# Another order for VectorE in the routing, rows turned block by block, and a branch ahead of a wait

**Profiler page.** The page is one execution under the profiler, slowest core; times in us unless marked ns, Lnnn a source line. Parts: engine busy times, 40 slices in busy tenths (PEclk is TensorE's granted clock), DMA queues, the critical chain, the costliest instruction groups (busy, mean ns, idle before and its releaser), DMA issues. The chain is left out here.

```text
span 1041.2 us, 21125 instructions
## 1 busy us (share of the span) xinstructions
PE 943.6 (91%) x7748; PEld 616.8 (59%) x7749; DVE 652.2 (63%) x1272; ACT 539.3 (52%) x857; POOL 143.6 (14%) x166
## 2 busy tenths in 40 slices
PE   5898988499999999999999999999999959975796
PEld 4444534267766666766776767677664438862453
DVE  5376786265666556566556665665666776677773
ACT  3655687155665545555556655654654213234674
POOL 0000000202102101210111210112016810002000
PEclk9989988799999999999999999999999979997999
DMA  8770633657885765776668776857887510000001
GB/s 290 247 234 1 232 131 132 199 159 240 263 263 182 244 194 189 242 260 195 217 213 255 228 252 211 252 201 233 260 240 230 162 47 1 1 0 1 1 21 61
DMA packets 164882, 181.76 MB, mean 175 GB/s; under 512 B 54609, under 2 KB 132433, under 8 KB 164850
## 3 DMA queue, kind: packets, MB, share of 16 engines
q1 hardware_dynamic: 152338, 147.35, 43.5%
q0 software_dynamic: 9808, 32.12, 9.7%
q10 hardware_dynamic: 2704, 1.87, 0.6%
HBM read 155.09 MB, written 14.68 MB: 163 GB/s over the span
## 5 line engine op out<-in xcount | busy, mean ns | idle before, releaser
L1083 DVE SCALAR_TENSOR_TENSOR w_lo<-raw_first,w_hi 128x1024 f16<-128x1024 f32 x144 | 172.6, 1223 | 82.4 <-ACT w_hi L577 80.6
L844 PE MATMUL pa<-x,w_hi 128*128 128x256 f16 (+2 forms) x576 | 172.5, 299 | 22.7 <-issue 13.3
L845 PE MATMUL pa<-x,w_hi 128*128 128x256 f16 (+2 forms) x576 | 172.3, 299 | 0.0
L846 PE MATMUL pa<-x,w_lo 128*128 128x256 f16 (+2 forms) x576 | 172.3, 299 | 0.0
L844 PE MATMUL pb<-x,w_hi 128*128 128x256 f16 (+2 forms) x576 | 170.9, 297 | 0.0
L845 PE MATMUL pb<-x,w_hi 128*128 128x256 f16 (+2 forms) x576 | 170.7, 296 | 0.0
L846 PE MATMUL pb<-x,w_lo 128*128 128x256 f16 (+2 forms) x576 | 170.6, 296 | 0.0
L577 ACT ACTIVATE w_hi<-raw_first 128x1024 f16<-128x1024 f32 x144 | 147.8, 1049 | 0.0
L585 ACT CAST early<-between 128x320 f16<-128x320 f32 (+1 forms) x144 | 68.4, 475 | 147.0 <-DVE between L1088 143.9
L1083 DVE SCALAR_TENSOR_TENSOR w_lo<-raw_last,w_hi 128x1024 f16<-128x1024 f32 x72 | 88.2, 1225 | 82.8 <-ACT w_hi L577 82.8
L1093 DVE TENSOR_TENSOR early<-between,early 128x320 f16<-128x320 f32 (+1 forms) x144 | 74.1, 515 | 74.8 <-ACT early L585 74.7
(11 more groups left out here) (272 smaller groups left out, 1621.2 us busy)
## 6 DMA issues: line engine op xcount, KB each, us to landing
raw_first<-in_gate_up SPq DMA_DIRECT2D x96, 512.0 KB, 4.8
raw_last<-in_gate_up SPq DMA_DIRECT2D x32, 512.0 KB
raw_first<-in_down SPq DMA_DIRECT2D x32, 512.0 KB, 4.3
raw_last<-in_down SPq DMA_DIRECT2D x32, 512.0 KB
chunks<-in_f SPq DMA_DIRECT2D x16, 704.0 KB, 5.9
slot_y<-chunks POOLq DMA_DIRECT2D x16, 512.0 KB, 3.2
chunks<-in_f SPq DMA_DIRECT2D x6, 768.0 KB, 4.6
raw_first<-in_sgate SPq DMA_DIRECT2D x6, 512.0 KB, 6.4
```

Source lines behind the costliest of these rows:

```text
L844: T.matmul(out, hi_a, hi_b, start=first, stop=False, **flags)
L845: T.matmul(out, hi_a, lo_b, start=False, stop=False, **flags)
L846: return T.matmul(out, lo_a, hi_b, start=False, stop=last, **flags)
L1083: V.scalar_tensor_tensor(w_lo[:, j % RING, c], raw[j % RING][:, c], W_SCALE, w_hi[:, j % RING, c], ALU.mult, ALU.subtract).then_inc(split_ ...
```

**Starting point.**

| what | before |
|---|---|
| median of 3 runs | 1042.9 us |
| span of the profiled execution | 1041.2 us |
| TensorE busy over the span | 943.6 us (91%) |
| VectorE busy over the span | 652.2 us (63%) |
| ScalarE busy over the span | 539.3 us (52%) |
| TensorE busy and granted clock, 133.2 to 143.2 us | 5.99 of 10 us, 0.93 |
| the same, 143.2 to 150 us | 6.79 of 6.8 us, 0.60 |
| the same, 155 to 160 us | 2.17 of 5 us, 0.89 |
| the same, 160 to 165 us | 5.00 of 5 us, 0.50 |
| the same, 185 to 190, 190 to 195 and 195 to 200 us | 1.30, 0.00 and 0.37 of 5 us |
| the same, 200 to 250 us | 50.00 of 50 us, 0.97 |
| TensorE's waits over 204 to 815 us (the experts) | 5.1 us in all, 16 times, longest 0.3 us |

**Computes.**

```python
x = _rmsnorm(hidden_states, ln_weight).reshape(-1, H)        # 1024 x 512
logits = x @ router_weight                                   # 1024 x 16
probs = jax.nn.softmax(logits, axis=-1)
top_vals, top_idx = jax.lax.top_k(probs, TOP_K)
aff = jnp.zeros((T, E), x.dtype).at[jnp.arange(T)[:, None], top_idx].set(top_vals)
gu = jnp.einsum('th,ehi->eti', x, gate_up_proj)              # 16 x 512 x 2048
gate, up = jnp.split(gu, 2, axis=-1)
h = jax.nn.silu(gate) * up
expert_out = jnp.einsum('eti,eih->eth', h, down_proj)        # 16 x 1024 x 512
routed = jnp.einsum('te,eth->th', aff, expert_out)
sh = jax.nn.silu(x @ shared_gate_w) * (x @ shared_up_w)
shared = sh @ shared_down_w
return (routed + shared).reshape(B, S, H)
```

**Patch.** VectorE's program for unit 0 and the routing stands in another order: `hidden(0, 4)` comes ahead of `number`, `hidden(0, 5)` ahead of `place`, both halves of `lo(0, 4)` ahead of `find_places`, `hidden(0, 7)` ahead of the second half of the marks, and the copy of the lists ahead of the first two `lo` of unit 1. ScalarE's order is changed to fit. Rows have one semaphore for each block of 128, and SyncE turns a block when that block is there; the first gather reads its indices from the lists themselves. TensorE's branch on an expert's size stands ahead of the wait for its rows.

```diff
-        rows_in = sem("rows_in")
+        rows_in = [sem(f"rows_in{j}") for j in range(UNIT_COLS)]
...
-                    sp.wait_ge(rows_in, U * (16 * len(ROUTED)))
-                    sp.nop(nofuse=True)
                     for j, w in enumerate(ROUTED):
+                        sp.wait_ge(rows_in[j], U * 16)
+                        sp.nop(nofuse=True)
                         turn_rows(j, rows16[0:w, j, :], w)
...
-            def gather(u):
-
-                pool.wait_ge(turned_in, u * (16 * len(ROUTED)))
-                pool.nop(nofuse=True)
-                nc.gpsimd.tensor_copy(slot_ids[:, :], lists[:, bass.ds(u * UNIT_COLS, UNIT_COLS)]).then_inc(ids_ready, 1)
-                pool.wait_ge(ids_ready, u + 1)
-                pool.nop(nofuse=True)
+            def gather_rows(ids):
                 for j, w in enumerate(ROUTED):
                     pool.indirect_dma_start(
                         out=rows16[0:w, j, :], out_offset=None, in_=io["tokens"],
-                        in_offset=bass.IndirectOffsetOnAxis(ap=slot_ids[0:w, j:j + 1], axis=0)).then_inc(rows_in, 16)
+                        in_offset=bass.IndirectOffsetOnAxis(ap=ids[0:w, j:j + 1], axis=0)).then_inc(rows_in[j], 16)
+
+            def gather_next(u):
+
+                pool.wait_ge(turned_in, (u + 1) * (16 * len(ROUTED)))
+                pool.nop(nofuse=True)
+                nc.gpsimd.tensor_copy(slot_ids[:, :], lists[:, bass.ds((u + 1) * UNIT_COLS, UNIT_COLS)]).then_inc(ids_ready, 1)
+                pool.wait_ge(ids_ready, u + 1)
+                pool.nop(nofuse=True)
+                gather_rows(slot_ids)
...
-            gather(0)
+            gather_rows(lists)
             n = rounds_of(pool)
             with pool.Fori(0, n * EXPERTS) as u:
-                gather(u + 1)
+                gather_next(u)
                 store(u)
...
             silu(0, 5, HALF)
+            hi(0, 4, 1)
             make_ternary(6)
+            silu(0, 6, HALF)
             hidden_high(0, 5, HALF)
-            hi(0, 4, 1)
-            silu(0, 6, HALF)
+            hi(0, 5, 0)
             make_ternary(7)
+            silu(0, 7, HALF)
+            hi(0, 5, 1)
             hidden_high(0, 6, HALF)
-            hi(0, 5, 0)
-            silu(0, 7, HALF)
+            hidden_high(0, 7, HALF)
             make_ternary(8)
-            hidden_high(0, 7, HALF)
-            hi(0, 5, 1)
...
             with pe.Fori(0, n * EXPERTS) as u:
-                pe.wait_ge(turned_in, (u + 1) * (16 * len(ROUTED)))
                 few = pe.value_load(narrow[0:1, bass.ds(u, 1)], min_val=0, max_val=1)
                 with pe.If(few > 0):
+                    pe.wait_ge(turned_in, (u + 1) * (16 * len(ROUTED)))
+                    pe.nop(nofuse=True)
                     unit(u + 1, tiles_of(NARROW))
                 with pe.Else():
+                    pe.wait_ge(turned_in, (u + 1) * (16 * len(ROUTED)))
+                    pe.nop(nofuse=True)
                     unit(u + 1, ROUTED)
...
-            def hidden(U, m, n):
+            def hidden(U, m, n, first_unit=False):
                 dve.wait_ge(silu_ready, U * FH + m + 1)
+                if first_unit and m >= 2:
+                    dve.wait_ge(h_ready, m - 1)
...
             lo(0, 3, 1)
+            hidden(0, 4, HALF, first_unit=True)
             number()
-            hidden(0, 4, HALF)
+            hidden_low(0, 4, HALF)
+            hidden(0, 5, HALF, first_unit=True)
             place()
-            hidden_low(0, 4, HALF)
             z_low(6)
             z_low(7)
             lo(0, 4, 0)
+            lo(0, 4, 1)
             find_places()
-            hidden(0, 5, HALF)
+            hidden(0, 6, HALF, first_unit=True)
+            hidden_low(0, 5, HALF)
             mark(0)
-            hidden_low(0, 5, HALF)
-            lo(0, 4, 1)
-            hidden(0, 6, HALF)
+            hidden(0, 7, HALF, first_unit=True)
             mark(1)
             hidden_low(0, 6, HALF)
             lo(0, 5, 0)
-            hidden(0, 7, HALF)
             hidden_low(0, 7, HALF)
             lo(0, 5, 1)
-            lo(1, 0, 0)
-            lo(1, 0, 1)
             dve.wait_ge(list_summed, 1)
             V.tensor_copy(lists[:, :], list_ps).then_inc(listed, 1)
-            for j, half in HALVES[2:AHEAD]:
+            for j, half in HALVES[0:AHEAD]:
                 lo(1, j, half)
```

More of the change, by code:

```diff
@@ L475, in _ @@
             pool.wait_ge(listed, 1)
-            gather(0)
+            gather_rows(lists)
             n = rounds_of(pool)
             with pool.Fori(0, n * EXPERTS) as u:
-                gather(u + 1)
+                gather_next(u)
                 store(u)
-            pool.wait_ge(rows_in, n * (EXPERTS * 48) + 48)
-            pool.nop(nofuse=True)
+            for j in range(UNIT_COLS):
+                pool.wait_ge(rows_in[j], n * (EXPERTS * 16) + 16)
+                pool.nop(nofuse=True)
             with pool.If(n < 2):
@@ L1281, in _ @@
             lo(0, 1, 1)
-            hidden(0, 0, HALF)
+            hidden(0, 0, HALF, first_unit=True)
             z_low(0)
@@ L1286, in _ @@
             lo(0, 2, 0)
-            hidden(0, 1, HALF)
+            hidden(0, 1, HALF, first_unit=True)
             z_low(2)
@@ L1291, in _ @@
             lo(0, 2, 1)
-            hidden(0, 2, HALF)
+            hidden(0, 2, HALF, first_unit=True)
             choose()
@@ L1296, in _ @@
             affinities()
-            hidden(0, 3, HALF)
+            hidden(0, 3, HALF, first_unit=True)
             z_low(4)
```

**Effect.** The kernel now needs 1.2% less time.

The changed kernel took 1029.77 us, the median of 4 runs (1026.66 to 1031.51), beside 1042.31 us (1039.56 to 1045.14, 4 runs) for the kernel before. The ratio is 0.9878, with a 95% interval of 0.9853 to 0.9903: 12.7 us less by the ratio (0.0122 of 1042.3), 10.1 to 15.3 by its interval. The profiled execution's span went from 1041.2 to 1029.0 us.

What follows compares the result with a forecast made beforehand. The prediction took TensorE's start on the first expert as the bound: 185.5 instead of 199.63 us, 14 us earlier, with all TensorE work behind it shifting along, gave 1028.5 us, range 1024 to 1034.

Steps and rivals of the forecast that it cites:

- What set the end: TensorE's first expert: starts at 184 to 188, say 185.5 us, instead of 199.63, 14 us earlier; all behind shifts along.
- The branch: TensorE ahead of the first expert: the branch and its code, up to 5 us, overlap the wait for turned tokens.
- strongest contrary case: VectorE's reordered queue delays marks; early branching refetches code in 16 units at 0.5 us or more; 1047; slower 0.03.
- The copy of the lists: VectorE: the list copy, at 180.02 us behind two w_lo, now follows the list sums, near 172.5 us.
- The order of unit 0: Gate and up end near 150, not 157 us; marks still about 167; sums wait some 5, end 172, not 176.
- slow clock behind the wait of 2.8 us: TensorE in unit 0: after the w_lo wait its clock was near 0.5, some 3 us lost.
- Turned tokens: Ahead of the first expert: only the last transpose follows the last rows; tokens are turned near 183 us.
- index copy: Ahead of the first gather: the copy of its indices, 1.07 us, is gone.
- What was given back: Behind the first expert's start: all work is TensorE's and shifts along with the 14 us.

Runs made afterwards that it cites:

- late copy: Changed kernel with two w_lo of the first expert put back ahead of VectorE's copy of the lists: 1031.63 us, ratio 0.9901.

**Why the prediction was right.**

I predicted 1028.5 us, between 1024 and 1034, and the kernel took 1029.8.

**What set the end.** I held that TensorE's start on the first expert, which waits for its gathered and turned tokens, carries the whole gain, that it comes 14 us earlier, and that all behind it shifts along. The traces have it 14.1 us earlier, counted from the slot counts, and the span 12.2 us shorter. The main cause of the measured 12.7 us is that two waits in the chain from the lists to the first expert are gone: VectorE's copy of the lists stood behind two weight splits of the next unit, which wait for ScalarE, and came 4.1 us after the sums; and TensorE needed 5.5 us from the last turned token to its first product. With these two parts alone on the kernel before, it took 1032.27 us beside 1041.88 (ratio 0.9897, 0.9866 to 0.9928), which is 10.7 us of the 12.7; the ratio of the whole change is 0.9878.

**The branch.** I said that branch and code, up to 5 us, would overlap the wait. They did: 0.18 us from token to product instead of 5.47. With the branch put back behind the wait it was 6.7 us and the ratio 0.9931; with only the register load ahead of the wait it was still 5.4 us, so the branch and the code behind it are what costs. In each of the five traces with the branch behind the wait, one packet of instructions is moved in between, and the product comes 1.7 us after its end. In the strongest contrary case I had the code fetched again in each of 16 units at 0.5 us or more. That doesn't happen: the later waits are 0.3 us each with the branch on either side. Its end of 1047 us didn't add up either: 16 times 0.5 us is 8 us, which takes back half of the 14, and the marks that it held back had no price. They ended 36.5 us after the slot counts instead of 35.9.

**The copy of the lists.** I had it near 172.5 instead of 180.0 us. It stood at 173.79 in a trace that was 1.04 us late, so the forecast was 0.25 us off. Alone on the kernel before, the early copy brought the lists from 49.2 to 42.2 us after the slot counts (41.9 with the whole change), and it was worth 6.3 us (1035.97 beside 1041.88). Some 3 of these 7 us in the trace stem from the clock, which fell in the trace of the kernel before and not in this one. The two splits held the copy wherever the sums ended: in the run with the branch alone the sums ended 1.7 us earlier than before, and the copy stood at the same 49.2 us.

**The order of unit 0.** Here the forecast credited the new order with more than it earns. I said that the gate and up products end 7 us earlier, that the marks end when they always did, and that the list sums would therefore wait some 5 us and end 4 us earlier. The products ended 7.1 us earlier, the marks 0.6 us later, the wait was 6.1 us and the sums ended 3.2 us earlier. But nearly all of the 3.2 us is the clock of the one execution that I read. I took the slow clock behind the wait of 2.8 us, some 3 us, for a fixed cost. In the kernel before 14 products behind that wait came 0.43 us apart instead of 0.22, in the run with the branch alone 6, and in three other runs with the same wait none. Without it the old order ends the sums at 42.2 us, the new one at 41.9. In the changed kernel with the old order put back, the first expert started 0.3 us later and the ratio was 0.9891 beside 0.9878; the two intervals overlap, so how much of the order's work is left, between nothing and 3 us, stays open. The traced execution also took 1026.98 us, 3.3 us under the median of its kernel. On the kernel before, the new order alone took 1040.94 us beside 1043.00 (ratio 0.9976, 0.9958 to 0.9995), some 2.5 us; there it also brought the copy of the lists 3.4 us forward, since the two splits ahead of it came earlier. VectorE's marks, which end 36 us after the slot counts in either order, bound the list sums in the new order alone. In the old one TensorE's own products reach the sums 3.4 us behind the marks even where the clock holds (at 39.2 us). The new order lets the sums start 2.6 us earlier, at 36.6, but behind a wait of 6.1 us, and at the low clock they take 5.3 us instead of 2.9: the clock takes 2.4 of the 2.6 us back.

**Turned tokens.** I had them near 183 us, with only one turn behind the last rows and 1.07 us less for the index copy. They came at 186.4, or 185.4 without the shift, 2.4 us later than forecast. The first gather came 1.28 instead of 1.77 us behind the copy, so 0.5 of the 1.07 us was won, and gather to turned tokens took 11.4 instead of 12.4 us. From the copy to the turned tokens the forecast had 10.5 us and it took 12.6. This term was wrong by 2.1 us, and as I allowed about 2.5 us for code behind the tokens where 0.18 was needed, the two errors cancelled, which was luck: I had the first expert at 185.5 and it started at 186.61, or 185.57 without the shift. The turn by block was not tried by itself; first gather to turned tokens took 9.3 to 12.4 us in the five traces with it (mean 10.8) and 11.5 to 14.1 us in the five without it (mean 12.7), so it is worth some 2 us there by these means, in a stretch that varies by 3.

**What was given back.** I had everything behind the first product shift along. It does but for 1.0 us, of which 0.7 are lost in the first expert up to its third hidden tile: the third weight piece is loaded behind the turns. Where the start was pulled ahead by the branch without the turns being early, the loss was 4 to 4.6 us (645.1 and 644.5 us to the end of unit 17 instead of 640.5), and the branch alone brought 2.8 us and not 5. The turns by block may help here too, which I had not counted: ScalarE had the third piece 3.3 to 5.2 us behind the turned tokens in the five traces with them, and 5.2 to 6.2 us in the five without.

**What to carry to other kernels.**

Follow the chain that releases the starved engine link by link, and look at each link for work that merely stands ahead of it in program order: a copy of 0.36 us behind two splits that nobody needed yet cost 4 us or more. Where an engine branches on data and then waits for data, let it branch first, if the branch's operand is ready early. Before a start is counted as won, look at what the next supply hangs on. Before a slow clock is counted as a cost, look whether the clock falls in every execution.

**What the runs showed of the hardware.**

- The first branch into the experts' code held TensorE 5.4 to 7.3 us in the five traces with the branch behind the wait, though the register load takes 0.3 us. The next 15 units showed gaps of 0.3 us. Between the turned tokens and the first product stands one packet of 16 KB of the instruction queue in each of these traces (times in us):

| kernel | tokens turned | packet starts | packet takes | first product | from packet's end | in all |
|---|---|---|---|---|---|---|
| before | 194.16 | 197.04 | 0.92 | 199.63 | 1.67 | 5.47 |
| changed, wait ahead of load and branch | 183.44 | 187.48 | 0.93 | 190.10 | 1.69 | 6.66 |
| changed, wait between load and branch | 183.34 | 186.16 | 0.92 | 188.78 | 1.70 | 5.44 |
| before and the new order | 193.03 | 196.30 | 2.34 | 200.34 | 1.70 | 7.31 |
| before and the early copy | 186.59 | 189.66 | 0.97 | 192.32 | 1.69 | 5.73 |

  The 1.7 us behind the packet are the same in all five. What differs is when it starts (2.8 to 4.0 us behind the tokens) and how long it takes; why the start differs stays open.
- The granted clock after the same wait of 2.83 us differed between executions: the first product behind it took 0.61 us in two traces and 0.39 us in three, and 14, 6, 0, 0 and 0 products were slow. Behind the wait of 4.0 us it fell in all five (12 or 13 slow products). It fell behind shorter stops too: 13 and 12 products were slow behind the stops of 2.10 and 2.23 us in the first expert, in the branch alone and in copy with branch. The lines of the branch alone and of the early copy alone:

```profile
160.44 0.61 PE L844 MATMUL ps<-w_hi,early 128*128 128x512 f16 x1 [2.83 <-DVE w_lo L1086]
```

```profile
160.01 0.39 PE L844 MATMUL ps<-w_hi,early 128*128 128x512 f16 x1 [2.83 <-DVE w_lo L1083]
```

- The time from the end of the queue's third turn to the release by the turned tokens was 1.5 to 1.8 us in six traces and 2.8 to 3.5 us in the four where TensorE branched while the turns were on their way (the changed kernel, its late copy, its old order, and copy with branch). In these four a packet of 16 KB of the instruction queue started within 1 us of the end of the third turn (183.33 and 183.67 us in the changed kernel), and in the other six none did within 4 us. That the branch's own fetch delays the turns would fit; no run takes it apart. If it does, the branch ahead of the wait costs some 1 to 2 us of the 5 that it saves.
